# The order of the opening: A's tiles ahead of the other weights, and the first product's weights split tile by tile

### What does this kernel compute?

```python
W = weights[condition]
y = jnp.einsum('bct,bcd->bdt', x, W)          # 64x64 matrix per item
xf = y.reshape(-1, 1024)                      # 8192 rows
scores = xf @ Wr.T                            # 64 experts
top_vals, top_idx = jax.lax.top_k(scores, 16)
gates = softmax(top_vals)                     # G: gates at top_idx, 0 elsewhere
h = jnp.einsum('nd,krd->nkr', xf, A)          # K=64, R=16: A is 1024x1024
out = jnp.einsum('nkr,kdr->nd', h * G[:, :, None], B)
return x + 2.0 * out
```

### What does the change do?

SyncE loads x's first two blocks and A's tiles 2 and 3 early, then the router's weights, then the rest of A. The matrices of the first pair of groups are shared out anew among the queues. TensorE turns three tiles of A, conditions two blocks of x and starts the first product; the other five tiles of A and the router's weights are turned between that product's output tiles. The high and low parts of the first product's weights are made tile by tile (`first_hi`, `first_lo`), and those of the first two blocks of x straight from PSUM (`first_batch_hi`, `first_batch_lo`). A one-element activation comes first on ScalarE. `turn_b(0)` stands ahead of the last two evictions of A on VectorE, and `weights_hi(0, 1)` ahead of the sixth on ScalarE. The diff leaves out how the semaphores of the matrices are counted.

```diff
             return lo_place({B11: NT4}.get(w, w))
+        def first_piece(a, m):
+            return a[:, :, m * P:(m + 1) * P]
         def a_stage(m):
             return w_f32[3 + m // 2][:, 0, 2 * (m % 2):2 * (m % 2) + 2, :].rearrange("p a d -> p (a d)")
...
         COPIED = {0: (out_t, 0), 2: (out_u, 1), 3: (out_t, 2), 6: (out_t, 3)}
         ADDED = {1: (out_t, 0), 4: (out_t, 1), 5: (out_u, 2)}
+        def turn_bank(m):
+            return 0 if m == 1 else 2
         def halves(a, half):
             return a[:, 2 * half:2 * half + 2, :]
...
             sp.dma_start(cond_sb[0:1, :, :], cond[0:2 * PITEMS].rearrange("(o s b) -> o s b", o=1, b=PITEMS)
                          ).then_inc(cond_in, 16)
+            load_x(0, 0)
+            load_a(sp, 2)
+            load_x(0, 1)
+            sp.wait_ge(cond_in, 16)
+            load_cond_weights(sp, 0, 0, range(TILES // 2, TILES))
+            load_a(sp, 3)
+            load_x(0, 2)
+            load_cond_weights(sp, 0, 1, range(TILES // 2, TILES))
             for h in range(2):
                 sp.dma_start(wr_stage[h * K:(h + 1) * K, :], w_router).then_inc(wr_landed, 16)
-            load_x(0, 0)
-            sp.wait_ge(cond_in, 16)
-            load_cond_weights(sp, 0, 0, range(TILES // 2))
-            load_x(0, 1)
-            for m in range(2, MC):
+            load_x(0, 3)
+            for m in range(4, MC):
                 load_a(sp, m)
-            load_x(0, 2)
             load_b(0)
-            load_x(0, 3)
             load_x(0, 4)
             load_x(0, 5)
             store_b(0)
...
                                     base=0, pattern=[[-1, P]], channel_multiplier=1).then_inc(consts, 1)
             pool.wait_ge(cond_in, 16)
-            load_cond_weights(pool, 0, 1, range(TILES))
+            load_cond_weights(pool, 0, 1, range(TILES // 2))
             for r in range(1, UPAIRS):
                 if r > 1:
                     pool.wait_ge(cond_next[r % 2], 16 * (r // 2))
...
             def router_out(i):
                 act.wait_ge(wr_ps, i + 1)
                 nc.scalar.activation(wr_t[:, i * JB:(i + 1) * JB, 0:K],
-                                     bank_a[:, i, :].rearrange("p (j q) -> p j q", j=JB)[:, :, 0:K],
+                                     bank_a[:, 2 + i, :].rearrange("p (j q) -> p j q", j=JB)[:, :, 0:K],
                                      ACT.Copy).then_inc(wr_out, 1)
             def a_evict(m):
                 act.wait_ge(a_ps, 2 * m + 1)
                 nc.scalar.activation(a_place([B11, T3][m // HK])[:, :, (m % HK) * P:(m % HK + 1) * P],
-                                     bank_a[:, (2 * m + 2) % 4, :].rearrange("p (j q) -> p j q", j=JB),
+                                     bank_a[:, turn_bank(m), :].rearrange("p (j q) -> p j q", j=JB),
                                      ACT.Copy).then_inc(a_out[0], 1)
             def keep(r, k):
...
                     act.wait_ge(m_ps, HK * (PROD * r + pair // 2 - 1))
                 nc.scalar.activation(batch_split(r, pair)[:, 0, :, :], y_block(0, pair), ACT.Copy).then_inc(y_hid, 1)
+            def first_batch_hi(pair):
+                act.wait_ge(y_ps, pair + 1)
+                for i in range(2):
+                    last = nc.scalar.activation(by_item(batch_split(0, pair)[:, 0, i, :]), conditioned(pair, i), ACT.Copy)
+                last.then_inc(y_hid, 1)
             def keep_scores(r):
                 act.wait_ge(y_used, 4 * r + 4)
...
                 if phase == 0:
                     if PW[j] in A_MADE:
                         act.wait_ge(a_made, A_MADE[PW[j]])
-                    elif PW[j] == B11:
-                        act.wait_ge(a_out[0], HK)
                     else:
                         act.wait_ge(a_out[1], {B21: HK, B22: MC}[PW[j]])
                     if j >= 3:
...
                     act.wait_ge(w_in[j], 16)
                 src = a_place(PW[j]) if phase == 0 else w_f32[j][:, 1, :, :]
                 nc.scalar.activation(w7[j][:, 0, :, :], src, ACT.Copy).then_inc(w_hid, 1)
+            def first_hi(m):
+                act.wait_ge(a_out[0], m + 1)
+                done = w_hid if m == HK - 1 else w0_hid
+                nc.scalar.activation(first_piece(w7[0][:, 0, :, :], m), first_piece(a_place(PW[0]), m), ACT.Copy
+                                     ).then_inc(done, 1)
             def up_hi(p, half):
...
             for m in (0, 1):
                 load_a(act, m)
+            act.wait_ge(consts, 1)
+            nc.scalar.activation(sg0[:, 0:1], ident[:, 0:1], ACT.Copy)
             act.wait_ge(cond_in, 16)
-            load_cond_weights(act, 0, 0, range(TILES // 2, TILES))
+            load_cond_weights(act, 0, 0, range(TILES // 2))
+            for m in range(3):
+                a_evict(m)
+                first_hi(m)
+            for pair in range(2):
+                first_batch_hi(pair)
+            for pair in range(2):
+                act.wait_ge(y_lod, pair + 1)
+                keep(0, pair)
+            a_evict(3)
+            first_hi(3)
+            keep(0, 2)
             for i in range(2):
                 router_out(i)
-            for m in range(4):
-                a_evict(m)
-            weights_hi(0, 0)
-            keep(0, 0)
-            batch_hi(0, 0)
-            for m in (4, 5):
-                a_evict(m)
-            keep(0, 1)
-            batch_hi(0, 1)
-            for m in (6, 7):
-                a_evict(m)
-            keep(0, 2)
+            keep(0, 3)
+            a_evict(4)
+            weights_hi(0, 1)
+            a_evict(5)
             for q in range(UPAIRS):
                 more = q + 1 < UPAIRS
                 for j in range(PROD):
...
                         for m in range(HK):
                             copy_out(p, m)
                             if p == 0:
-                                if m == 0:
-                                    keep(0, 3)
-                                elif m == 1:
+                                if m == 1:
+                                    a_evict(6)
                                     keep(0, 4)
                                     batch_hi(0, 2)
+                                    a_evict(7)
                                     keep(0, 5)
-                                    weights_hi(0, 1)
                                 elif m == 2:
                                     keep(0, 6)
                                     keep(0, 7)
                                     batch_hi(0, 3)
-                                else:
+                                elif m == 3:
                                     weights_hi(0, 2)
                             elif j == 0:
                                 if m == 0:
...
                 dve.wait_ge(a_ps, 2 * m + 2)
                 nc.vector.tensor_copy(lo_place([B21, B22][m // HK])[:, :, (m % HK) * P:(m % HK + 1) * P],
-                                      bank_a[:, (2 * m + 3) % 4, :].rearrange("p (j q) -> p j q", j=JB)
+                                      bank_a[:, turn_bank(m) + 1, :].rearrange("p (j q) -> p j q", j=JB)
                                       ).then_inc(a_out[1], 1)
             def batch_lo(r, pair):
...
                 to = batch_split(r, pair)
                 nc.vector.tensor_tensor(to[:, 1, :, :], y_block(0, pair), to[:, 0, :, :].bitcast(F32),
                                         ALU.subtract).then_inc(y_lod, 1)
+            def first_batch_lo(pair):
+                dve.wait_ge(y_hid, pair + 1)
+                to = batch_split(0, pair)
+                for i in range(2):
+                    last = nc.vector.tensor_tensor(by_item(to[:, 1, i, :]), conditioned(pair, i),
+                                                   by_item(to[:, 0, i, :].bitcast(F32)), ALU.subtract)
+                last.then_inc(y_lod, 1)
             def add_scores(r):
...
             def weights_lo(phase, j):
                 dve.wait_ge(w_hid, PROD * phase + j + 1)
-                if phase == 0 and j > 0:
+                if phase == 0:
                     dve.wait_ge(a_made, 3 if j < 4 else 4)
                 src = a_place(PW[j]) if phase == 0 else w_f32[j][:, 1, :, :]
                 nc.vector.tensor_tensor(w7[j][:, 1, :, :], src,
                                         w7[j][:, 0, :, :].bitcast(F32), ALU.subtract).then_inc(w_lod, 1)
+            def first_lo(m):
+                if m == HK - 1:
+                    dve.wait_ge(w_hid, 1)
+                    done = w_lod
+                else:
+                    dve.wait_ge(w0_hid, m + 1)
+                    done = w0_lod
+                nc.vector.tensor_tensor(first_piece(w7[0][:, 1, :, :], m), first_piece(a_place(PW[0]), m),
+                                        first_piece(w7[0][:, 0, :, :].bitcast(F32), m), ALU.subtract).then_inc(done, 1)
             def up_combine(q, j, half):
...
                 nc.vector.tensor_tensor(io[q % IOS][:, tile, ds], chain_of(q, j), io[q % IOS][:, tile, ds],
```

(74 more changed lines are left out.)

### What did one profiled run look like?

How to read it: one execution, slowest core, us unless ns; L and a number is a source line. 1 busy time by engine, 2 the same in 40 slices (tenths; PEclk the granted TensorE clock), 3 DMA queues, 4 the chain that set the end, 5 groups by cost and what they waited for, 6 DMA issues and landing times.

```text
span 1376.0 us, 25115 instructions
## 1 busy us (share of the span) xinstructions
PE 1360.7 (99%) x10056; PEld 1098.0 (80%) x10056; DVE 874.4 (64%) x1434; ACT 432.0 (31%) x641; POOL 62.9 (5%) x126
## 2 busy tenths in 40 slices
PE   6999999999999999999999999999999999999999
PEld 5787787877877878778778888888888888888887
DVE  5882744626726537356179867776677776677764
ACT  4544324333343243233344312222122221222220
POOL 1201102002001010020000000000000000000000
PEclk9999999999999999999999999999999999999999
DMA  7424443243442334432456866666666665666651
GB/s 253 124 77 165 142 130 113 83 148 110 136 148 91 110 136 148 139 117 77 147 192 240 297 235 214 238 223 213 212 218 237 226 214 208 224 226 230 220 199 62
DMA packets 164467, 238.11 MB, mean 173 GB/s; under 512 B 11646, under 2 KB 128254, under 8 KB 162814
## 3 DMA queue, kind: packets, MB, share of 16 engines
q1 hardware_dynamic: 159902, 233.41, 49.5%
q0 software_dynamic: 3840, 1.97, 0.6%
q10 hardware_dynamic: 608, 1.11, 0.2%
HBM read 156.76 MB, written 77.59 MB: 170 GB/s over the span
## 4 chain that ended last, share of the span: by engine, by line
PE 97%; DVE 1%; DMA 1%; SPq 1%; issue 0%; ACT 0%
PE chain_a L1224 25%; PE bank_a L1199 25%; PE bank_bc L1199 19%; PE chain_c L1224 13%; PE chain_b L1224 6%; PE bank_bc L1145 4%; PE bank_bc L1159 4%; DVE w_f L821 1%; DMA w_f<-in_L_ffn_A 0%; DMA x_in<-in_x 0%; DVE w_f L778 0%; DVE w L842 0%; SPq L312 0%; DVE b_turned L811 0%; SPq L307 0%
## 5 line engine op out<-in xcount | busy, mean ns | idle before, releaser
L1224 PE MATMUL chain_a<-w,op 128*128 128x512 f32 x1536 | 363.9, 389 | 0.0
L1199 PE MATMUL bank_a<-slot,w 128*128 128x512 f32 x1536 | 360.6, 392 | 0.4 <-ACT w_f L600 0.4
L1224 PEld LDWEIGHTS chain_a<-w,op 128*128 128x128 f32 x1536 | 288.3, 188 | 59.9
L1199 PEld LDWEIGHTS bank_a<-slot,w 128*128 128x128 f32 x1536 | 285.8, 188 | 61.9 <-issue 1.4
L1199 PE MATMUL bank_bc<-slot,w 128*128 128x512 f32 x1152 | 266.1, 390 | 0.0
L1199 PEld LDWEIGHTS bank_bc<-slot,w 128*128 128x128 f32 x1152 | 215.6, 188 | 51.0 <-issue 6.5
L1224 PE MATMUL chain_c<-w,op 128*128 128x512 f32 x768 | 184.5, 389 | 0.0
L1224 PEld LDWEIGHTS chain_c<-w,op 128*128 128x128 f32 x768 | 144.1, 188 | 29.9
L974 DVE TENSOR_TENSOR io<-chain_a,io 128x512 f32<-128x512 f32 x128 | 88.2, 689 | 121.2 <-PE chain_a L1224 121.2
L688 ACT ACTIVATE op<-p 128x512 fp32r<-128x512 f32 x96 | 57.1, 626 | 294.0 <-DVE p L936 231.4
L785 DVE TENSOR_TENSOR slot<-b,slot 128x1024 fp32r<-128x1024 f32 x32 | 39.2, 1224 | 171.3 <-ACT slot L620 171.3
(11 more groups left out here) (61 smaller groups left out, 865.6 us busy)
## 6 DMA issues: line engine op xcount, KB each, us to landing
p<-h_dram SPq DMA_DIRECT2D x32, 1024.0 KB, 7.9
gt<-g_dram SPq DMA_DIRECT2D x256, 128.0 KB
io<-in_x SPq DMA_DIRECT2D x32, 1024.0 KB, 5.3
out<-io SPq DMA_DIRECT2D x31, 1024.0 KB, 3.9
x_in<-in_x SPq DMA_DIRECT2D x57, 512.0 KB, 4.4
h_dram<-out_t SPq DMA_DIRECT2D x96, 256.0 KB, 2.3
h_dram<-out_u SPq DMA_DIRECT2D x8, 1024.0 KB, 5.2
b_stage<-in_L_ffn_B SPq DMA_DIRECT2D x8, 512.0 KB, 4.3
```

The costliest lines, as they stand in the source:

```text
L1199: last = nc.tensor.matmul(up_bank(j, m), w7[j][:, a, c, m * P:(m + 1) * P], o[:, b, c % 2, :], start=(first and c == 0 and i == 0), stop=( ...
L1224: last = nc.tensor.matmul(chain_of(q, j), o[:, a, kt, :], w[:, b, kt, :], start=(first and kt == 0 and i == 0), stop=(kt == HK - 1 and i = ...
```

### How long did it take before?

| | before |
|---|---|
| median of 3 runs | 1377.81 us (1377.49 to 1378.42) |
| profiled execution, its own time | 1377.72 us |
| span of that execution | 1376.0 us |
| TensorE busy | 1360.7 us, 99% of the span |
| VectorE busy | 874.4 us, 64% |
| ScalarE busy | 432.0 us, 31% |
| share of TensorE in the chain that ended last | 97% |

### What happened to the run time?

Run time stayed within half a per cent, up by 0.40%.

The changed kernel took 1383.09 us (median of 7 runs, 1380.93 to 1385.76) against 1377.49 us (7 runs, 1376.41 to 1380.28) for the kernel before on the same chip: a ratio of 1.0040, interval 1.0031 to 1.0049. It is slower by about 5.6 us, outside the predicted range.

The account below looks back on a forecast made before the run. TensorE was taken to set the end, with only its opening pauses (12.1 us) savable; of some 3.1 us gained at the second product VectorE takes back about 2, leaving 1.1 us: 1376.7 us, range 1374.9 to 1379.0 us.

Parts of the forecast that it names:

- 19 us: Opening: turning, conditioning, routing and output tiles between the first product's start and A's last turned tile, which comes at 34 us.
- The first product's start: Opening: the first product was to start near 15.0 us instead of 24.73 us.
- 11.3 us: Opening: forecast time of the first conditioning, which needs matrices with loads issued until 8.33 us; 16.35 us before.
- instead of 3.7 us: First conditioning to first product: 1.16 us conditioning, 1.08 on ScalarE, 1.28 on VectorE and the gaps.
- VectorE as the next limit: Before the second product's second half: VectorE's combinations begin at 34.8 us; low part of x's fourth block ends about 50.0 us.
- 47.9 us: Second product's second half: its start by TensorE alone; before the change it started at 51.07 us.
- the 2 us it was priced at: Second product: VectorE, now the later one, takes back about 2 of some 3.1 us.
- forecast gain of 1.1 us: Whole kernel: what stays of some 3.1 us after VectorE takes back about 2 us.
- The prediction's strongest way to a slower kernel: Opening: matrices land 4 us later behind A and x, first product near 19 us, VectorE chain shifts; 1380.7 us.

### Why was the prediction wrong?

**The main cause: one load that waits for a buffer was placed ahead of loads that do not.** The load of x's third block waits until the first conditioning has freed its buffer. The change put it in SyncE's list ahead of half of the second group's matrices, the router's weights, the fourth block of x and four tiles of A. SyncE stood 5.6 us at that wait, the DMA engines fell to 104 GB/s in the window from 10 to 15 us (361 GB/s before), and the router's weights were issued at 19.59 us. With that one load moved behind the router's weights, and nothing else, the kernel took 1378.89 us, against 1383.09 us as changed and 1377.78 us for the kernel before beside it: ratio to before 1.0003 (0.9994 to 1.0012) in place of 1.0040 (1.0031 to 1.0049). The two profiled executions had the same mean clock, 0.996; there the moved load saved 3.2 us (1380.42 against 1383.62 us), and TensorE's idle time up to the third product was shorter by the same 3.2 us (10.8 against 14.0 us).

The Trainium skill, page "DMA: Bandwidth & Descriptors", section "Anatomy of one DMA — SWDGE (gpsimd) path", says that DMA engines do not wait on semaphores and that a wait is held on the issuing sequencer ahead of dispatch. The trace agrees for SyncE: it stood 5.6 us, and nothing behind the waiting load was issued.

**The step that failed: "19 us" from the first product's start to A's last turned tile.** The prediction added up TensorE's work in that stretch, at its durations of before, and took every load to be there. It measured 24.8 us (16.88 to 41.64 us). Of the difference of 5.8 us, 3.5 us are waits: 2.05 us for the router's weights, 1.19 us for the fourth block of x, 0.24 us for matrices. The rest is half clock: conditioning, turning and routing took 1.99, 1.97 and 2.83 us there instead of 1.16, 1.09 and 1.90 us, about 2.6 us more. Without both, the stretch would have been 18.6 us, so the sum of the work was right; what failed is that TensorE was taken to find every load landed and its clock full. The wait for a buffer was no secret: SyncE stands at such waits in the kernel before as well (15.5 us in five waits up to 40 us), but there behind the router's weights and A. The prediction did not follow it through the new order of the list.

**The first product's start was 1.9 us too early.** It was put at 15.0 us and came at 16.88 us. The matrices landed for a first conditioning at 12.27 us, not 11.3 us, because the last of them took 4.61 us from issue to landing; and from there to the product it was 4.61 us instead of 3.7 us, as the first conditionings ran at half clock (the first block 2.03 us instead of 1.16 us).

**A clock that falls was not in the sum at all.** The prediction used durations of the kernel before, whose clock column reads full throughout. The changed opening starts sooner but has gaps of 2.76, 2.05 and 1.19 us between short pieces, and the granted clock halved in the first one and in the last one. Up to the third product the same work kept TensorE busy for 53.2 us instead of 48.5 us. With turnings of the identity put into the gaps the column stayed at 1.00, with a mean of 0.999 or 1.000 in all seven executions, which shows that the idle time brought the fall. That kernel took 1381.95 us, 1.1 us less than the changed one by the medians and 2.0 us less between the two profiled executions. In the latter TensorE's own work was some 3.7 us shorter (about 49.5 us), but fillers and waits together came to about 15.6 us where the changed kernel waited 14.0 us. So the 4.0 us of extra busy time are not the price of the clock: 1.1 to 2.0 us came back as long as the loads were late, and how much of the rest is the fillers' doing no run shows.

The Trainium skill, page "TensorE: Matmul & The Clock Gate", section "Part 1: The HAM clock gate", says that the throttled state is the default and that activity releases it, 1.2 against 2.4 GHz. The trace agrees: 0.50 and 1.00 are the levels that the windows show outside of transitions, and 0.50 comes in and after gaps.

**What was right: VectorE as the next limit.** The prediction said that A's combinations, the second product's low weights and the low part of the fourth block of x would follow the last turned tile by some 16 us and stop the second product about 2 us. It was 15.96 us (41.64 to 57.60 us), and the stall was 1.77 us. The three terms give the whole miss: 15.0 + 19 + 16 = 50.0 us was forecast for the point where that product goes on, 16.88 + 24.76 + 15.96 = 57.6 us was measured, 7.6 us later; with the forecast gain of 1.1 us that makes a loss of 6.5 us, near the 5.9 us between the spans. That the size of the stall fits is in part luck: TensorE alone would have been there at 55.8 us (57.60 less 1.77 us) and not at 47.9 us, so both paths came late by nearly the same time. The stall was also worth less than the 2 us it was priced at. Turning A's last two tiles earlier took it away but left the kernel at 1382.04 us with the loads late. With the load moved as well the kernel took 1377.42 us, 1.47 us less than with the moved load alone. But five of the 11 executions with the moved load alone had a lower clock than any of these, and from the end of the first output tile to the third product the two traces differ by 0.4 us only, as 1.4 us of new waits for ScalarE and for a block of x stand in place of the stall. The earlier tiles are worth 0.4 us by the traces; what else is in the 1.47 us, the clock or mere spread, stays open.

**What was not won.** Even with both mended the kernel is as fast as before (0.9996, 0.9987 to 1.0005). TensorE starts 3.7 us sooner (4.79 against 8.52 us, the end of the wait for the router's weights), then waits 2.69 us for the first matrices and 1.25 us for VectorE ahead of the first product, and part of its opening runs at half clock. Up to the third product it is idle 10.5 us instead of 12.1 us, but busy 50.5 us instead of 48.5 us with the same work: what the waits gave, the clock took. How much the matrices alone hold back was not tried. The prediction's strongest way to a slower kernel, matrices 4 us late, was not what happened: they were 1.0 us later than forecast.

### What carries over to other kernels?

When loads are reordered, walk the issuing engine's list and mark every entry that waits for a buffer: all entries behind it inherit the wait, and a wait of 5.6 us there cost this kernel 4.2 us (1383.09 against 1378.89 us). A sum of an engine's work at full speed is a lower bound; before trusting it, put the issue and landing time of each load beside the moment at which the sum needs it. An earlier start with gaps can be worth less than a later one without them, since the gaps may also cost TensorE its clock.

### What did the runs show of the hardware?

The time of one program went with its clock. With the blocked load moved, 11 executions spread from 1377.23 to 1380.42 us, and the mean granted clock went with them: 1.000 in the two fastest, 0.996 in the two slowest (1380.36 and 1380.42 us). With the gaps filled the mean clock was 0.999 or 1.000 in all seven executions, and they lay within 1.0 us. The clock is not all that varies: the kernel before spread as far, from 1376.88 to 1380.08 us in 24 executions, at a mean clock of 0.999 or 1.000.

The clock shown for an idle TensorE can mislead. At the start of the run with A's last tiles turned earlier (loads as changed) the windows give a granted clock of 1.00 up to 10 us, yet the turnings of the first two tiles of A took 1.9 us each and the third 1.09 us:

```profile
4.60 3.80 PE L1180 MATMUL bank_a<-ident,w_f 128*128 128x128 f32 x16 [4.60 <-DMA w_f<-in_L_ffn_A]
8.61 1.09 PE L1180 MATMUL bank_a<-ident,w_f 128*128 128x128 f32 x8 [0.21 <-DMA w_f<-in_L_ffn_A]
```

The kernel before starts like that too: its first eight turnings, those of the router's weights, took 1.94 us, with 1.00 in the column. The durations look like half clock, whatever the column says; no run here shows it by the clock record itself.
